# Turning the rectified node chunks once, unsplit, in a four-stage graph network kernel

**Profiler page.** How to read it: one execution, slowest core, us unless ns; L and a number is a source line. 1 busy time by engine, 2 the same in 40 slices (tenths; PEclk the granted TensorE clock), 3 DMA queues, 4 the chain that set the end, 5 groups by cost and what they waited for, 6 DMA issues and landing times.

```text
span 1153.5 us, 20475 instructions
## 1 busy us (share of the span) xinstructions
PE 1135.2 (98%) x6097; PEld 952.3 (83%) x6097; DVE 848.1 (74%) x1485; ACT 666.3 (58%) x1351; POOL 406.4 (35%) x536
## 2 busy tenths in 40 slices
PE   9999999999999999999999999999999999999998
PEld 5677888888888888888888888888889788898786
DVE  9995788877777777777777777877888234177665
ACT  2666666767676767676766767676734123141362
POOL 2005565555565555555554555552000000002000
PEclk9999999999999999999999999999999999999999
DMA  8743522222222222222222222222101102022101
GB/s 253 290 151 123 210 87 72 86 73 83 76 76 83 79 81 77 82 71 87 70 89 70 86 73 80 79 76 52 47 1 68 43 20 89 0 74 73 46 1 46
DMA packets 27830, 95.86 MB, mean 83 GB/s; under 512 B 6629, under 2 KB 6879, under 8 KB 23698
## 3 DMA queue, kind: packets, MB, share of 16 engines
q0 software_dynamic: 18592, 54.42, 15.7%
q1 hardware_dynamic: 9072, 40.84, 10.2%
q10 hardware_dynamic: 130, 0.13, 0.1%
HBM read 86.52 MB, written 8.85 MB: 83 GB/s over the span
## 4 chain that ended last, share of the span: by engine, by line
PE 90%; DVE 6%; ACT 2%; issue 1%; DMA 0%; POOL 0%; DVEq 0%; ACTq 0%; POOLq 0%
PE ps L1026 13%; PE ps L1027 13%; PE ps L1028 13%; PE ps L1019 10%; PE ps L1020 9%; PE ps L1021 9%; PE ps L1034 3%; PE ps L1033 3%; PE ps L1124 3%; PE ps L1123 3%; PE ps L1128 2%; PE ps L1141 1%; PE ps L1284 1%; DVE ended L1638 1%; PE ps L1063 1%; DVE hot_hi L1632 1%
## 5 line engine op out<-in xcount | busy, mean ns | idle before, releaser
L1026 PE MATMUL ps<-we_hi,s_hi 128*128 128x512 f32 x664 | 267.4, 403 | 0.0
L1027 PE MATMUL ps<-we_lo,s_hi 128*128 128x512 f32 x664 | 259.8, 391 | 0.0
L1028 PE MATMUL ps<-we_hi,s_lo 128*128 128x512 f32 x664 | 259.7, 391 | 0.0
L599 POOL DMA_INDIRECT xg<-h_dram,node_picks x166 | 175.4, 1056 | 96.7 <-POOL node_picks L589 65.3
L737 ACT ACTIVATE m_hi<-msg 128x512 fp32r<-128x512 f32 x166 | 105.0, 632 | 168.2 <-DVE msg L1744 93.2
L593 POOL DMA_INDIRECT rbf<-in_edge,edge_picks x166 | 173.0, 1042 | 50.5 <-issue 36.3
L1749 DVE TENSOR_TENSOR m_lo<-msg,m_hi 128x512 fp32r<-128x512 f32 x166 | 115.0, 693 | 60.0 <-ACT m_hi L737 60.0
L1737 DVE TENSOR_TENSOR s_lo<-s,s_hi 128x1024 fp32r<-128x1024 f32 x83 | 101.7, 1225 | 69.2 <-ACT s_hi L731 45.2
L1028 PEld LDWEIGHTS ps<-we_hi,s_lo 128*128 128x128 f32 x664 | 124.7, 188 | 27.4
L1026 PEld LDWEIGHTS ps<-we_hi,s_hi 128*128 128x128 f32 x664 | 125.0, 188 | 21.4
L1027 PEld LDWEIGHTS ps<-we_lo,s_hi 128*128 128x128 f32 x664 | 125.3, 189 | 20.6
(11 more groups left out here) (307 smaller groups left out, 2440.1 us busy)
## 6 DMA issues: line engine op xcount, KB each, us to landing
fold_dram<-folded SPq DMA_DIRECT2D x6, 1024.0 KB, 5.3
wstage<-fold_dram SPq DMA_DIRECT2D x6, 1024.0 KB, 4.9
stage<-in_fold_a SPq DMA_DIRECT2D x3, 1024.0 KB, 16.6
stage<-in_fold_b SPq DMA_DIRECT2D x3, 1024.0 KB, 24.0
w_raw<-in_nodew SPq DMA_DIRECT2D x3, 1024.0 KB, 7.5
wstage<-in_selfw SPq DMA_DIRECT2D x3, 1024.0 KB, 5.0
rbf<-in_edge,edge_picks POOLq DMA_INDIRECT x166
xg<-h_dram,node_picks POOLq DMA_INDIRECT x166
```

The source lines that it names most:

```text
L599: pool.indirect_dma_start(xg[t.slot][:, j], None, h_dram, bass.IndirectOffsetOnAxis(ap=node_picks[t.slot][:, j:j + 1], axis=0)).then_inc(x ...
L1026: pe.matmul(outp, lh, rh, start=False, stop=False, skip_group_check=True)
L1027: pe.matmul(outp, lh, rl, start=False, stop=False, skip_group_check=True)
L1028: return pe.matmul(outp, ll, rh, start=False, stop=False, skip_group_check=True)
```

**Starting point.**

| | before |
|---|---|
| median of 3 runs | 1156.27 us (1155.58 to 1157.21) |
| the profiled execution: time, span | 1155.25 us, 1153.5 us |
| TensorE matmul busy | 1135.2 us (98%) |
| TensorE weight load busy | 952.3 us (83%) |
| VectorE, ScalarE, GpSimd busy | 848.1, 666.3, 406.4 us |
| TensorE's share of the chain that ended last | 90% |
| granted TensorE clock, mean | 0.997 |

**Computes.**

```python
h = jax.nn.relu(feat @ W_init.T)
for l in range(num_layers):          # 3
    h_self = h
    fwd_neigh = _mean_agg(h, src, dst, n) @ W_fwd[l].T
    bwd_neigh = _mean_agg(h, dst, src, n) @ W_bwd[l].T
    cat = jnp.concatenate((h_self, fwd_neigh, bwd_neigh), axis=1)
    h = jax.nn.relu(cat @ W_self[l].T)
```

**Modification.** ScalarE writes the rectified chunk twice, first unsplit into one of the two rows that held biases (`row_a`, `row_b`, by turns), then as `h_hi`. TensorE turns the unsplit chunk alone, four transposes into one bank, waiting for `plain_ready`. ScalarE takes `ht_hi` from that bank and VectorE `ht_lo` as the bank less `ht_hi`. The bias rows `b2` and `b4` are loaded while the last layer runs, not ahead of the projection. In a layer, the turn of the last chunk comes ahead of the wait for that chunk's `freed`.

```diff
+        plain_h = (row_a, row_b)
...
             for j, source in enumerate(sources):
                 if j == 0:
                     sp.wait_ge(filled, UNIT["aggT"] + 1)
-                    sp.dma_start(row_a[:], a["b2"].to_broadcast([P, F])).then_inc(bias2_in, 16)
...
                 sp.dma_start(wstage[:], source).then_inc(wstage_in, 16)
-            sp.wait_ge(res_ready, 2 * C)
-            sp.dma_start(row_b[:], a["b4"].to_broadcast([P, F])).then_inc(bias4_in, 16)
+                if j == 3 * LAYERS - 2:
+                    sp.dma_start(row_a[:], a["b2"].to_broadcast([P, F])).then_inc(bias2_in, 16)
+                    sp.dma_start(row_b[:], a["b4"].to_broadcast([P, F])).then_inc(bias4_in, 16)
...
+            def rectified(c, b):
+
+                act.activation(plain_h[c % 2][0:NC], b[0:NC], ACT.Relu).then_inc(plain_ready, 1)
+                act.activation(h_hi[:, c], b[0:NC], ACT.Relu).then_inc(act_done, 1)
+
+            act.wait_ge(res_ready, 2 * C)
...
-                    act.activation(h_hi[:, c], bank(u)[0:NC], ACT.Relu).then_inc(act_done, 1)
+                    rectified(c, bank(u))
...
-                        act.activation(h_hi[:, c], b[0:NC], ACT.Relu).then_inc(act_done, 1)
+                        rectified(c, b)
...
-            def turn_back(c, unit_of, at):
-                for part, src in enumerate((h_hi, h_lo)):
-                    b = unit_of(at + part)
-                    for k in range(K):
-                        mm = pe.transpose(b[:, k * NC:k * NC + NC],
-                                          src[:, c, k * P:k * P + P].bitcast(F32), ident[0:NC, 0:NC])
-                    mm.then_inc(filled, 1)
...
+            def turn_back(c, b, made):
+
+                pe.wait_ge(plain_ready, made)
+                for k in range(K):
+                    mm = pe.transpose(b[:, k * NC:k * NC + NC], plain_h[c % 2][0:NC, k * P:k * P + P], ident[0:NC, 0:NC])
+                mm.then_inc(filled, 2)
...
-                    pe.wait_ge(freed, count(OUT_AT[c] + 1))
-                    turn_back(c, unit_of, at)
+                        turn_back(c, unit_of(at), made(c))
...
+                turn_back(C - 1, ps[:, 6], l * C + C)
                 pe.wait_ge(freed, count(OUT_END - WOVEN_UNITS))
-                turn_back(C - 1, lambda n: ps[:, 6 + n], 0)
...
-                        pe.wait_ge(freed, H1_AT["lin", c][0] + 1)
-                        turn_back(c, unit, u)
+                        turn_back(c, unit(u), c + 1)
...
-                    dve.tensor_copy(ht_lo[:, :, n], bank(u + 1)[:, 0:K * NC].rearrange("p (k n) -> p k n", k=K)).then_inc(freed, 2)
+                    dve.tensor_tensor(ht_lo[:, :, n], bank(u)[:, 0:K * NC].rearrange("p (k n) -> p k n", k=K),
+                                      ht_hi[:, :, n], op=ALU.subtract).then_inc(freed, 2)
```

More of the change, by code:

```diff
@@ L455, in build @@
         wstage_in, w_split, pads_ready = sem("wstage_in"), sem("w_split"), sem("pads_ready")
-        adj_split, adj_self = sem("adj_split"), sem("adj_self")
+        adj_split, adj_self, plain_ready = sem("adj_split"), sem("adj_self"), sem("plain_ready")
         peak_step, large_known = sem("peak_step"), sem("large_known")
@@ L1278, in by_two, with out_and_turn @@
                 return pe.matmul(outp, left[0], right[1], start=False, stop=stop)
-            def turn_back(c, unit_of, at):
-                for part, src in enumerate((h_hi, h_lo)):
-                    b = unit_of(at + part)
-                    for k in range(K):
-                        mm = pe.transpose(b[:, k * NC:k * NC + NC],
-                                          src[:, c, k * P:k * P + P].bitcast(F32), ident[0:NC, 0:NC])
-                    mm.then_inc(filled, 1)
-            def out_and_turn(count, unit_of, out_chunk):
+            def turn_back(c, b, made):
[3 more added lines that the diff above has]
+                mm.then_inc(filled, 2)
+            def out_and_turn(made, unit_of, out_chunk):
                 for what, c, at in WOVEN:
@@ L1292, in out_and_turn @@
                         continue
-                    if c == C - 1:
-                        continue
-                    pe.wait_ge(freed, count(OUT_AT[c] + 1))
-                    turn_back(c, unit_of, at)
+                    if c < C - 1:
+                        turn_back(c, unit_of(at), made(c))
             def layer(l, last, by_adj, ones_by):
@@ L1350, in layer @@
                     return out_chunk
-                out_and_turn(lambda n: count(16 + n), lambda n: layer_unit(16 + n), out_chunk)
+                out_and_turn(lambda c: l * C + (C + c + 1), lambda n: layer_unit(16 + n), out_chunk)
             conv_flat = (conv_hi, conv_lo)
@@ L1966, in out_and_turned @@
                         dve.wait_ge(act_done, acts(i + 1))
-                        dve.tensor_copy(ht_lo[:, :, c * NC:c * NC + NC],
-                                        bank_of(at + 1)[:, 0:K * NC].rearrange("p (k n) -> p k n", k=K)).then_inc(freed, 2)
+                        n = slice(c * NC, c * NC + NC)
+                        dve.tensor_tensor(ht_lo[:, :, n], bank_of(at)[:, 0:K * NC].rearrange("p (k n) -> p k n", k=K),
+                                          ht_hi[:, :, n], op=ALU.subtract).then_inc(freed, 2)
             def layer(l, last):
```

**Forecast.** The prediction took TensorE to set the end where the change acts. From 1156.27 us it took off 4.3 us for the layers and 0.1 us for the first weave, giving 1151.9 us, range 1149.7 to 1154.0 us.

**Outcome.** Run time stayed within half a per cent, down by 0.31%.

The changed kernel took 1152.80 us (1151.26 to 1153.62, 7 runs) and the kernel before 1156.07 us (1155.35 to 1157.38, 7 runs on the same chip). The ratio is 0.9969, with a 95% interval of 0.9959 to 0.9980: 3.6 us less by the ratio, 3.3 us by the medians.

What follows compares the result with a forecast made beforehand.

Steps and rivals of the forecast that it cites:

- A turn of eight transposes costs 0.86 us on the chain of waits, and half of it 0.43 us: On TensorE's chain: removing four of eight transposes saves 0.43 us for each of 15 turns, 6.4 us at most.
- The layers give the whole of it, ten turns, 4.3 us: In layers 0 and 1: the whole saving is kept, ten turns of 0.43 us, 4.3 us.
- VectorE's subtraction takes about 0.66 us, and ScalarE's second pass falls into slack in the layers: In layers 0 and 1: ScalarE's second ReLU, 0.60 us a chunk, falls into VectorE's slack; subtraction from PSUM takes 0.66 us.
- The first weave gives next to nothing: In the first weave: VectorE paces TensorE, the wait spends the saving, lin(4) starts about 867.0 us; 0.1 us for five turns.
- The bias rows cost nothing: Bias loads: they come a whole stage ahead of their use and cost nothing.

**Why the prediction was nearly right, and which term was too large.**

A turn is the transposing of one finished node chunk on TensorE; a weave is a stretch in which such turns stand between the products of the chunks. The first weave belongs to the projection, and each graph layer has its own; the fifth turn of a weave falls into the next layer's sums. The main cause of the measured 3.3 us is that TensorE set the pace in the weaves of graph layers 0 and 1, and that each of the eight turns there lost four of its eight transposes: these two stretches went from 30.81 to 29.11 us each, 3.40 us together. With the layers' turns changed alone the time was 0.9972 of the kernel before, with the first weave's alone 0.9999, with both 0.9969.

- *A turn of eight transposes costs 0.86 us on the chain of waits, and half of it 0.43 us.* Right: 0.43 us after.
- *The layers give the whole of it, ten turns, 4.3 us.* This is the term that was too large. The ten turns gave 1.70 + 1.70 us in the weaves, 0.24 us for layer 0's fifth, and nothing for layer 1's fifth (the stretch from it to the end went from 142.47 to 142.57 us, where the traces have 142.3 to 143.2): 3.6 us. The fifth turn lies at the head of the next layer's sums, and I looked only at whether VectorE, which forms the low part of each chunk, had slack. At the end of those sums TensorE needs the layer's third weight; in layer 2 of the kernel before, its low part was done only 0.05 us ahead of the matmul that reads it. This weight comes through one staging tile, load after load, each behind the split of the weight ahead of it, and that chain starts as ScalarE is done with the fifth turn's high part. In the kernel before, ScalarE took this part after the first four of the eight transposes, so dropping the other four moved the chain hardly at all: in layer 0 it began 0.63 us behind the start of the turn before (873.03 - 872.40) and after (875.12 - 874.49), with the first weight's high part right behind it, and in layer 2 VectorE began the third weight's low part 24.69 us behind the start of the fifth turn before, and 24.68 us after. TensorE arrives 0.43 us sooner and waits: the step onto the third weight in layer 2 went from 0.23 to 0.66 us. Splitting the first two weights of a layer one step of the sums sooner took that wait away in layer 0 (the step from 0.53 to 0.24 us) and shortened the stretch between the turns of layers 0 and 1 by 0.33 and 0.26 us, which shows the loads as the limit there; in layer 2 it did not help in the one execution taken, in which the load of the second weight took 6.3 us instead of 4.8, so what limits that layer otherwise stays open.
- *VectorE's subtraction takes about 0.66 us, and ScalarE's second pass falls into slack in the layers.* Right: the subtraction took 0.67 us on average, as the copy had, and both weaves shrank by 1.70 us where four halves are 1.72.
- *The first weave gives next to nothing, since VectorE's reciprocals of the degree rows, 2.1 us each, pace TensorE and the second ScalarE pass delays them.* Right in mechanism, and near in size: 0.02 us for its four turns and 0.15 us of 0.43 for its fifth, which lies in layer 0's sums, where I had put 0.1 us for all five. The weave took 24.70 us before and 24.68 after. Its fifth product, which I put at 867.0 us in the time of the trace before instead of 866.39, began at 868.88 - 2.11 = 866.77 us, with 0.95 us of idle ahead of it: the delay was 0.38 us and not 0.6. Its third product was not delayed, but with TensorE there sooner the idle ahead of it grew from 0.64 to 1.04 us. With the reciprocals moved behind the split that TensorE needs, the weave with its fifth turn fell from 25.11 to 22.58 us, and both idles were gone.
- *The bias rows cost nothing.* Right as far as can be measured: with the loads moved and only the first weave's turns changed, the time was 0.9999 of the kernel before, with an interval of 0.9990 to 1.0008. Of the two only `b2` had been loaded ahead of the projection (issued at 820.3 us); `b4` was issued at 1086.8 us in the kernel before and at 1018.2 us after.

The sum was 4.4 us, and the trace shows 3.7 us from the first weave on. The Trainium skill's page "Perfetto Trace Analysis", section "Identifying the Most-Contended Engine", says that the busy share of the matmuls is no good measure of how close TensorE is to its limit. No run here measures that limit; what the traces show is that the share is an average over the span: it is 98% before and after, while in the first weave of the changed kernel TensorE idled 1.99 of 25.11 us for VectorE.

**What to carry to other kernels.**

Price a matmul by what a row of them adds to the chain and not by its listed duration, and count the saving turn by turn: ask at each what TensorE would meet next if it came sooner. Where the next operand comes from a chain that starts at the same event as the work you shorten (here staged weights behind a turn's first half), the shortening does not reach the chain, and its gain ends in a wait. An extra pass on an engine with much idle time still costs where the work of another engine, taken in a fixed order, stands behind it (0.38 us at one product here); putting the urgent instruction ahead of the long one in that queue gave more here (2.5 us in one stretch, in one trace) than four shortened turns.

**What the runs showed that was not expected.**

The stretch ahead of the first weave, alike in all six kernels but for one bias load, ended between 847.8 and 852.8 us, so a single execution can't rank edits of 3 us; stretches cut at the same turns agreed within 0.02 us in the weaves of the layers wherever their code was the same. And a wait for several semaphores was named in the trace after the ScalarE write ("1.04 <-ACT ht_hi"), while the matmul began at 860.78 us, 0.11 us after VectorE's split (from 860.06 for 0.61 us) had ended, and came sooner once VectorE's order alone was changed.
